# Sorting 12500 edges inside a graph kernel: records moved by scatters in place of one-hot products, and one-hots compared in 16 bits

## The chip, the cores and the metric

The kernel runs on one core of a Trainium2 chip. The time is device microseconds of one execution, and the kernel before was timed three times.

## The reference, cut to what matters

The input is 10000 node vectors of 512 numbers and 12500 edges (`src`, `dst`). A graph layer forms, for every edge, an attention score from two numbers of its end nodes, takes a softmax over the edges with the same `src`, and adds up the weighted vectors of the `dst` nodes; splines and an expert layer follow.

```
e = leaky_relu(s[row] + t[col])
m = segment_max(e, row);  ex = exp(e - m[row])
att = ex / segment_sum(ex, row)[row]
agg = segment_sum(att[:, None] * h[col], row)
```

The kernel wants the edges in order of `row`, so that a segment is a run of neighbours. The sort that brings them into that order is what changes here; what it must deliver is a table of 12544 places (98 tiles of 128), each with the row, the column and the score `s[row] + t[col]` of the edge that belongs there.

## The kernel before, in words

The kernel is a row of stages with barriers between them: node statistics and the scores `s` and `t` (`node_phase`), the sort (`sort_phase`), softmax, gathering of edges, a carry stage, the long layer stage, and the experts. Each `nc.Block()` holds one program per engine (TensorE, VectorE, ScalarE, GpSimd, SyncE), ordered by semaphores alone, and ends with a barrier over the engines. Each engine works through its own list in order; SyncE (SP) issues plain transfers from its queue, GpSimd (POOL) issues those with an index per record.

The sort has three blocks. An edge sits at lane p of tile t (partition p, column t of a 128 x 98 table); its row number is split into `high` (of 128) and `low`.

1. **One-hots and histogram** (lines 362 to 452). VectorE compares a ramp with `low` and `high` of rows (lines 404, 406) and of columns (408, 410), so that `one_low` has 128 and `one_high` 80 columns for every tile. From the two of the rows TensorE adds up a histogram over all edges (line 442); VectorE copies it (414) and, with two more products, makes from it the first place of each row (`start`).
2. **Ranks** (lines 455 to 531). For each tile TensorE makes its histogram (475), turns its one-hots (480) and looks up, by products (489, 490), the first place of each edge's row and the two parts of its score. VectorE adds the histogram to a running one (523), picks the looked-up numbers of the tile before with accumulating operations (512 and 514, which read a product from PSUM), and counts the earlier edges of the same row within the tile (527, which reads two tables from SBUF). SyncE meanwhile stores zeros into `slot_dram`, for a later stage: eight stores in all, one in the first block, five in the second, two in the third (`clear`, line 357).
3. **Moving** (lines 535 to 591). Place is `first + rank`, split into tile and lane (553 to 561). For each of 98 tiles VectorE makes a one-hot of the lane, one of the tile, and the score laid on the lane's (567 to 570); ScalarE lays row and column on it (546); TensorE adds the product of the two into one PSUM table of 98 x 384 (585), in four rotating buffers. VectorE copies the table to `c.sorted` (575). Then comes the barrier, and the softmax stage starts with a store of the sorted rows (741).

Elsewhere in the kernel GpSimd issues indexed transfers already: gathers of edge vectors (line 802), and scatters of results and of 8-byte records (1151, 1153, 1556). Lines 826 and 828 are two VectorE operations on weights that run beside the gathers.

Of the kernel before, what the change touches and what calls it, by code (L numbers as in the profile page):

```python
# [5 lines left out]
P = 128  # L6
N_NODES, D, N_EDGES = 10000, 512, 12500
CH = D // P
NT = 80
NP = NT * P  # L10
LT = -(-N_NODES // P)
ET = 98
# [21 lines left out]
def wide(ap, shape):  # L34

    return ap.broadcast_to(shape)


def past(v):


    return max(v, 0) if isinstance(v, int) else v
# [262 lines left out]

def sort_phase(nc, m, c, row, col, base_w, spline_w, slot_dram, meta_dram):


    U = 2
    with ExitStack() as ctx:  # L310
# [3 lines left out]
        natf = m.sb("natf", [ET, 2, P])  # L314
        payload = m.sb("payload", [P, 3, ET])
        rc, score = payload[:, 0:2, :], payload[:, 2, :]
        rci = m.sb("rci", [P, 2, ET], I32)
# [16 lines left out]
        first = m.sb("first", [P, ET])  # L334
        pos = m.sb("pos", [P, ET])
        posi = m.sb("posi", [P, ET], I32)
        poshi = m.sb("poshi", [P, ET], I32)
        pos_tile = m.sb("pos_tile", [P, ET])
        pos_lane = m.sb("pos_lane", [P, ET])
        B3 = 4  # L340
        tile_hot = [m.sb(f"tile_hot{b}", [P, ET]) for b in range(B3)]
        lane_hot = [m.sb(f"lane_hot{b}", [P, P]) for b in range(B3)]
        values = [m.sb(f"values{b}", [P, 3, P]) for b in range(B3)]
        psC = m.ps("psC", [P, NT])
# [3 lines left out]
        psG = [m.ps(f"psG{b}", [P, 3, NT]) for b in range(U)]  # L348
        psV = m.ps("psV", [ET, 3, P])
        step = m.sem("step")  # L350
# [4 lines left out]
        def clear(sp, first, end):  # L355
            for e in range(first, end, 2):
                sp.dma_start(slot_dram.rearrange("(n p) d -> p n d", p=P)[:, e * ST:(e + 2) * ST, :],
                             wide(cleared[:, :].unsqueeze(1), [P, 2 * ST, 2 * D])).then_inc(blank_stored, 16)
# [3 lines left out]
        with nc.Block() as block:  # L362
            turned, counted, summed = m.sem("turned"), m.sem("counted"), m.sem("summed")

# [19 lines left out]
            def _(dve):  # L384
# [4 lines left out]
                for b in range(U):  # L389
# [13 lines left out]
                dve.wait_ge(split_ready, 1)  # L403
                dve.tensor_tensor(one_low[:, 0, :, :], wide(c.iota_f[:, :].unsqueeze(1), [P, ET, P]),
                                  wide(low[:, 0, :].unsqueeze(2), [P, ET, P]), ALU.is_equal)
                dve.tensor_tensor(one_high[:, :, 0, :], wide(c.iota_f[:, 0:NT].unsqueeze(1), [P, ET, NT]),
                                  wide(high[:, 0, :].unsqueeze(2), [P, ET, NT]), ALU.is_equal).then_inc(step, 1)
                dve.tensor_tensor(one_low[:, 1, :, :], wide(c.iota_f[:, :].unsqueeze(1), [P, ET, P]),
                                  wide(low[:, 1, :].unsqueeze(2), [P, ET, P]), ALU.is_equal)
                dve.tensor_tensor(one_high[:, :, 1, :], wide(c.iota_f[:, 0:NT].unsqueeze(1), [P, ET, NT]),  # L410
                                  wide(high[:, 1, :].unsqueeze(2), [P, ET, NT]), ALU.is_equal)

# [42 lines left out]
        with nc.Block() as block:  # L455
            hist_done, hot_turned, hots_ready, looked_up, added = (
                m.sem(s) for s in ("hist_done", "hot_turned", "hots_ready", "looked_up", "added"))
            picked = m.sem("picked")

# [44 lines left out]
            @block.sync  # L504
            def _(sp):
                clear(sp, 2, 12)

            @block.vector
            def _(dve):
                def pick(t, b):  # L510
# [5 lines left out]
                                             accum_out=score[:, at]).then_inc(picked, 1)  # L516

                def tile(t, b):
                    at = bass.ds(t, 1)
                    dve.wait_ge(hist_done, t + 1)  # L520
                    dve.wait_ge(added, t)
                    dve.wait_ge(looked_up, t)
                    dve.tensor_tensor(running[:, 1 - b, 0, :], running[:, b, 0, :], psH[b], ALU.add).then_inc(added, 1)
                    if not (isinstance(t, int) and t == 0):
                        pick(t - 1, 1 - b)

                    dve.scalar_tensor_tensor(junk[:, b, 0:P], rowb[:, at, :].squeeze(1), rc[:, 0, at], c.after[:, :],
                                             ALU.is_equal, ALU.mult, accum_out=rank[:, at])

                turns(dve, tile)  # L530
                dve.wait_ge(looked_up, ET)
                pick(ET - 1, 1)


        with nc.Block() as block:
            place_ready, lane_ready, values_ready, hot_ready, moved, all_moved = (
                m.sem(s) for s in ("place_ready", "lane_ready", "values_ready", "hot_ready", "moved", "all_moved"))
            s3 = m.sem("s3")

            @block.scalar  # L540
            def _(act):
                def tile(t, b):
                    act.wait_ge(lane_ready, t + 1)
                    act.wait_ge(moved, past(t - B3 + 1))
                    for j in range(2):
                        done = act.activation(values[b][:, j, :], lane_hot[b][:, :], ACT.Copy, scale=payload[:, j, bass.ds(t, 1)])
                    done.then_inc(values_ready, 1)

                turns(act, tile, B3)

            @block.vector
            def _(dve):
                dve.tensor_tensor(pos[:, :], first[:, :], rank[:, :], ALU.add).then_inc(s3, 1)
                dve.wait_ge(s3, 1)
                dve.tensor_copy(posi[:, :], pos[:, :]).then_inc(s3, 1)
                dve.wait_ge(s3, 2)
                dve.tensor_scalar(poshi[:, :], posi[:, :], 7, None, ALU.logical_shift_right).then_inc(s3, 1)
                dve.wait_ge(s3, 3)
                dve.tensor_copy(pos_tile[:, :], poshi[:, :]).then_inc(s3, 1)
                dve.wait_ge(s3, 4)  # L560
                dve.scalar_tensor_tensor(pos_lane[:, :], pos_tile[:, :], -float(P), pos[:, :], ALU.mult, ALU.add).then_inc(place_ready, 1)
                dve.wait_ge(place_ready, 1)

                def tile(t, b):
                    at = bass.ds(t, 1)
                    dve.wait_ge(values_ready, past(t - B3 + 1))
                    dve.tensor_scalar(lane_hot[b][:, :], c.iota_f[:, :], pos_lane[:, at], None, ALU.is_equal).then_inc(lane_ready, 1)
                    dve.wait_ge(moved, past(t - B3 + 1))
                    dve.tensor_scalar(tile_hot[b][:, :], c.iota_f[:, 0:ET], pos_tile[:, at], None, ALU.is_equal)
                    dve.tensor_scalar(values[b][:, 2, :], c.iota_f[:, :], pos_lane[:, at], score[:, at],  # L570
                                      ALU.is_equal, ALU.mult).then_inc(hot_ready, 1)

                turns(dve, tile, B3)
                dve.wait_ge(all_moved, 1)
                dve.tensor_copy(c.sorted[:, :, :], psV[:, :, :])

            @block.tensor
            def _(pe):

                pe.matmul(psV[:, :, :], zeros_row(c)[:, 0:ET], zeros_row(c)[:, :], start=True, stop=False)  # L580

                def tile(t, b):
                    pe.wait_ge(values_ready, t + 1)
                    pe.wait_ge(hot_ready, t + 1)
                    pe.matmul(psV[:, :, :], tile_hot[b][:, :], values[b][:, :, :], start=False, stop=False).then_inc(moved, 1)

                turns(pe, tile, B3)
                pe.matmul(psV[:, :, :], zeros_row(c)[:, 0:ET], zeros_row(c)[:, :], start=False, stop=True).then_inc(all_moved, 1)

            @block.sync  # L590
            def _(sp):
                clear(sp, 12, NEXP)
                sp.wait_ge(blank_stored, 16 * (1 + NEXP // 2))

# [1088 lines left out]
def build(nc, x, row, col, wt, a2, base_w, spline_w, switch_w, switch_b, expert_w, expert_b, out):  # L1683
    with ExitStack() as ctx:
# [3 lines left out]
        c.ones, c.ident, c.tri, c.after = (m.sb(s, [P, P]) for s in ("ones", "ident", "tri", "after"))  # L1688
        c.swdge = m.sem("swdge", 2 + 2 + 2 + 4 + 4 + ST)
        c.st = m.sb("st", [P, 2, NT])  # L1690
# [24 lines left out]
        part_dram = nc.dram_tensor("part_dram", [EP + P, D], F32, kind="Internal").ap()  # L1715
        slot_dram = nc.dram_tensor("slot_dram", [NSLOT, 2 * D], F32, kind="Internal").ap()
        meta_dram = nc.dram_tensor("meta_dram", [NSLOT, 2], F32, kind="Internal").ap()
        c.scale, c.unscale = m.sb("scale", [P, 1]), m.sb("unscale", [P, 1])
        c.slot_write, c.slot_prob = m.sb("slot_write", [P, FT], U32), m.sb("slot_prob", [P, FT])
        c.weights_loaded, c.experts_loaded = m.sem("weights_loaded", NPC), m.sem("experts_loaded", 3)  # L1720
        with ExitStack() as whole:

            memory = lambda name, numbers: [whole.enter_context(nc.sbuf_tensor(f"{name}{n}", [P, 4, D], F32)) for n in numbers]
            c.weights = memory("weights", range(EARLY))
            sort_phase(nc, m, c, row, col, base_w, spline_w, slot_dram, meta_dram)
            c.weights += memory("weights", range(EARLY, NPC))
# [43 lines left out]
```

## Time and profile before

| | us |
|---|---|
| median of 3 runs (2944.84 to 2962.8) | 2950.72 |
| the profiled execution | 2952.28 |
| its span, first to last instruction | 2950.5 |
| sort, first two blocks and what stands ahead of them (123 to 272) | 149.0 |
| sort, third block (272 to 341) | 69.0 |

The span is the time between the first and the last instruction of the profiled execution; what lies around it is 1.8 us. A row of the timeline gives the start within the span, the duration, the engine, the line of the kernel, the operation, what it writes and reads, and in brackets the idle time ahead and what ended it.

### The profile page before, as it was taken

Reading aid. Unit: us, or ns where it says so; the run is one execution under the profiler, and the core shown is the slowest. Engines: PE = TensorE matmul, PEld = TensorE weight load, DVE = VectorE, ACT = ScalarE, POOL = GpSimd, SP = SyncE. Lnnn points to the kernel's source line nnn. Section 1 sums busy time; section 2 is a strip of 40 time slices with the busy share of each in tenths; the row PEclk is TensorE's granted clock in tenths of the full one; section 3 lists DMA queues with packets and bytes.
Section 4 is the critical chain, followed back from the end, with each engine's and each line's share of the span. In section 5 each row is a group of like instructions: output and inputs, shape, how many; then the busy total and the mean of one; then the engine's idle time right before and its main releaser. Section 6 shows DMA issues by size and latency. Waiting matters only on the chain. (4 is left out here: it accounts for less than half of the span.)

```text
span 2950.5 us, 45468 instructions
## 1 busy us (share of the span) xinstructions
PE 2666.0 (90%) x12914; PEld 1384.2 (47%) x12914; DVE 2272.7 (77%) x5011; ACT 1475.1 (50%) x2392; POOL 885.8 (30%) x1066
## 2 busy tenths in 40 slices
PE   8689745559999999999999999999999999949997
PEld 7667312224444444444444444444444444424443
DVE  7899778757777777777777777777777777737885
ACT  4425634455555555666655556655555556511110
POOL 5500088612222222222222222222222222214444
PEclk6579867779999999999999999999999999979999
DMA  5698467611111111111111111111111111039997
GB/s 184 208 363 324 177 238 260 232 38 33 54 52 49 53 50 53 53 53 53 53 53 50 48 47 47 41 43 41 41 39 41 38 39 39 33 122 301 274 294 202
DMA packets 227052, 325.66 MB, mean 110 GB/s; under 512 B 125899, under 2 KB 126321, under 8 KB 225584
## 3 DMA queue, kind: packets, MB, share of 16 engines
q1 hardware_dynamic: 191088, 233.94, 25.0%
q0 software_dynamic: 35904, 91.03, 9.3%
q8 instruction: 24, 0.39, 0.1%
q14 instruction: 36, 0.29, 0.0%
HBM read 158.19 MB, written 164.01 MB: 109 GB/s over the span
## 5 line engine op out<-in xcount | busy, mean ns | idle before, releaser
L1201 PE MATMUL l_ps_out<-weights,l_f_hi 128*128 128x512 f16 x5056 | 1505.0, 379 | 0.0
L1201 PE MATMUL l_ps_out<-weights,l_f_lo 128*128 128x512 f16 x2528 | 958.6, 379 | 0.0
L1201 PEld LDWEIGHTS l_ps_out<-weights,l_f_hi 128*128 128x128 f16 x5056 | 495.1, 98 | 562.2 <-issue 1.3
L1252 ACT ACTIVATE work<-l_ps_agg,g_mid 128x512 f32<-128x512 f32 x316 | 201.1, 694 | 541.1 <-PE l_ps_agg L1193 541.1
L1160 POOL TENSOR_SCALAR l_ve<-l_mv 128x1 f32<-128x1 f32 x79 | 35.0, 442 | 1195.0 <-DVE l_mv L1437 1195.0
L1201 PEld LDWEIGHTS l_ps_out<-weights,l_f_lo 128*128 128x128 f16 x2528 | 247.5, 98 | 298.8 <-issue 0.8
L1278 ACT CAST l_f_hi<-work 128x1024 f16<-128x1024 f32 x158 | 166.8, 1056 | 255.1 <-DVE work L1333 255.1
L1586 PE MATMUL x_ps_y<-x_w_hi,x_hT 128*128 128x512 f16 x768 | 238.7, 382 | 25.8 <-issue 11.0
L904 PE MATMUL e_ps<-e_normal,e_weight 128*128 128x512 f32 x196 | 116.8, 761 | 106.7 <-issue 80.2
L1409 DVE SCALAR_TENSOR_TENSOR l_f_lo<-weights,l_f_hi 128x512 f16<-128x512 f32 x79 | 54.7, 692 | 203.6 <-ACT l_f_hi L1305 203.6
L1266 ACT ACTIVATE l_side<-l_ps_agg,g_mid 128x512 f16<-128x512 f32 x316 | 202.6, 707 | 0.0
L1338 DVE TENSOR_TENSOR l_f_lo<-work,l_f_hi 128x1024 f16<-128x1024 f32 x158 | 193.1, 1222 | 5.7 <-ACT l_f_hi L1278 0.2
L1326 DVE TENSOR_TENSOR work<-work 128x1024 f32<-128x1024 f32 x158 | 192.8, 1221 | 2.8 <-ACT work L1273 2.8
L1333 DVE TENSOR_TENSOR work<-work 128x1024 f32<-128x1024 f32 x158 | 193.5, 1225 | 0.6
L1327 DVE TENSOR_TENSOR work<-work 128x1024 f32<-128x1024 f32 x158 | 192.9, 1221 | 0.0
L1201 PE MATMUL l_ps_out<-spare,l_f_hi 128*128 128x512 f16 x632 | 187.8, 379 | 0.0
L1258 ACT ACTIVATE work<-work,g_mid 128x1024 f32<-128x1024 f32 x158 | 185.9, 1177 | 0.1
L1272 ACT ACTIVATE work<-work 128x1024 f32<-128x1024 f32 x158 | 169.4, 1072 | 8.4 <-DVE work L1322 2.5
L1273 ACT ACTIVATE work<-work 128x1024 f32<-128x1024 f32 x158 | 167.0, 1057 | 0.0
L1602 ACT ACTIVATE x_w_hi<-g_expert_w,x_scale 128x1024 f16<-128x1024 f32 x32 | 35.0, 1141 | 257.1 <-DVE x_scale L1635 257.1
L1556 POOL DMA_INDIRECT out<-x_o,x_write x96 | 99.8, 1040 | 164.6 <-DVE x_o L1657 120.5
L1151 POOL DMA_INDIRECT slot_dram<-work,l_place x79 | 83.3, 1054 | 218.3 <-DVE l_place L1396 205.0
(296 smaller groups left out, 4463.3 us busy)
## 6 DMA issues: line engine op xcount, KB each, us to landing
slot_dram<-s_cleared SPq DMA_DIRECT2D x8, 6144.0 KB, 36.1
part_dram<-e_part SPq DMA_DIRECT2D x98, 256.0 KB, 3.3
x_x<-slot_dram SPq DMA_DIRECT2D x96, 256.0 KB, 4.6
n_x<-in_x SPq DMA_DIRECT2D x80, 256.0 KB, 2.8
work<-in_x SPq DMA_DIRECT2D x79, 256.0 KB, 2.5
out<-weights SPq DMA_DIRECT2D x79, 256.0 KB, 2.0
g_expert_w<-in_expert_w SPq DMA_DIRECT2D x16, 1024.0 KB, 7.1
weights<-in_spline_w SPq DMA_DIRECT2D x8, 1024.0 KB, 25.2
```

The source lines that it names most:

```text
L1201: mm = pe.matmul(ps_out[b][:, :], lhs[b][:, f, cols], split_rows(c, rhs, ch, f), start=first and f == fs[0] and ch == 0 and part == 0, sto ...
L1252: done = act.activation(y[g][:, j, :], flat(ps_agg[b]), ACT.Abs, bias=c.mid[:, 2 * g + j:2 * g + j + 1], scale=20.0)
L1258: act.activation(y[g][:, :, :], y[g][:, :, :], ACT.Abs, bias=c.mid[:, HB:HB + 1]).then_inc(y_ready, 1)
L1266: done = act.activation(side[g][:, j, :], flat(ps_agg[b]), ACT.Sign, bias=c.mid[:, 2 * g + j:2 * g + j + 1], scale=20.0)
L1272: act.activation(a2[q][:, :, :], a[q][:, :, :], ACT.Square)
L1273: act.activation(b2[q][:, :, :], b1[q][:, :, :], ACT.Square, scale=2.0).then_inc(sq_ready, 1)
L1278: act.copy(f_hi[b][:, 2 * g:2 * g + 2, :], b2[g][:, :, :]).then_inc(hi_ready, 1)
L1326: dve.tensor_tensor(a2[q][:, :, :], a[q][:, :, :], a2[q][:, :, :], ALU.mult).then_inc(a3_ready, 1)
L1327: dve.tensor_tensor(b2[q][:, :, :], b1[q][:, :, :], b2[q][:, :, :], ALU.mult).then_inc(b3_ready, 1)
L1333: dve.tensor_tensor(b2[q][:, :, :], b2[q][:, :, :], a2[q][:, :, :], ALU.subtract).then_inc(n_ready, 1)
L1338: dve.tensor_tensor(f_lo[b][:, at, :], b2[g][:, :, :], f_hi[b][:, at, :], ALU.subtract).then_inc(lo_ready, 1)
L1586: g = pe.matmul(ps_y[j % 3][:, :], hT[q][:, CH * low + ch, :], rhs[h][:, ch, :], start=ch == 0 and part == 0, stop=ch == CH - 1 and part == 2)
```

## The change

In the first block, low and high parts are written twice side by side as bf16 numbers (`twice`), the ramp is copied to bf16, and the four comparisons read them as pairs of neighbours. In the second block, `payload` keeps the three numbers of an edge side by side; after every second tile VectorE adds `first + rank` of two tiles into an integer `pos`, and GpSimd issues one indexed transfer for each tile, which writes 128 records of 12 bytes to their sorted rows in DRAM. SyncE stores all seven remaining blocks of zeros there, waits for all 98 scatters, and loads the sorted table; VectorE copies it to `c.sorted` in the order that the softmax stage reads. The third block is gone.

```diff
-        payload = m.sb("payload", [P, 3, ET])
+        payload = m.sb("payload", [P, ET, 3])
+        twice = m.sb("twice", [P, 2, 2, ET, 2], BF16)
+        ramp = m.sb("ramp", [P, P], BF16)
...
-                dve.tensor_tensor(one_low[:, 0, :, :], wide(c.iota_f[:, :].unsqueeze(1), [P, ET, P]),
-                                  wide(low[:, 0, :].unsqueeze(2), [P, ET, P]), ALU.is_equal)
...
+                dve.tensor_copy(ramp[:, :], c.iota_f[:, :])
+                for which, value in enumerate((low, high)):
+                    done = dve.tensor_copy(twice[:, which, :, :, :], wide(value[:, :, :].unsqueeze(3), [P, 2, ET, 2]))
+                done.then_inc(twice_ready, 1)
+                dve.wait_ge(twice_ready, 1)
+
+                def hot(out, n, which, j):
+                    return dve.tensor_tensor(out.rearrange("p t (a b) -> p t a b", b=2),
+                                             wide(ramp[:, 0:n].rearrange("p (a b) -> p a b", b=2).unsqueeze(1), [P, ET, n // 2, 2]),
+                                             wide(twice[:, which, j, :, :].unsqueeze(2), [P, ET, n // 2, 2]), ALU.is_equal)
+
+                hot(one_low[:, 0, :, :], P, 0, 0)
+                hot(one_high[:, :, 0, :], NT, 1, 0).then_inc(step, 1)
+                hot(one_low[:, 1, :, :], P, 0, 1)
+                hot(one_high[:, :, 1, :], NT, 1, 1)
...
             @block.sync
             def _(sp):
-                clear(sp, 2, 12)
+                clear(sp, 2, NEXP)
+                sp.wait_ge(scattered, 16 * ET)
+                sp.dma_start(moved[:, :, :].rearrange("t p j -> t (p j)"),
+                             sorted_dram.rearrange("(t p) j -> t (p j)", p=P)).then_inc(sorted_loaded, 16)
+                sp.wait_ge(blank_stored, 16 * (1 + NEXP // 2))
+
+            @block.gpsimd
+            def _(pool):
+                for t in range(ET):
+                    if t % 2 == 0:
+                        pool.wait_ge(pos_ready, t // 2 + 1)
+                    pool.nop(nofuse=True)
+                    pool.indirect_dma_start(sorted_dram, bass.IndirectOffsetOnAxis(pos[:, t:t + 1], 0), payload[:, t, :], None,
+                                            bounds_check=EP - 1, oob_is_err=False).then_inc(scattered, 16)
+                pool.wait_ge(scattered, 16 * ET)
...
+                def place(t):
+                    two = bass.ds(t, 2)
+                    dve.wait_ge(picked, t + 2)
+                    dve.wait_ge(ranked, t + 2)
+                    dve.tensor_tensor(pos[:, two], first[:, two], rank[:, two], ALU.add).then_inc(pos_ready, 1)
...
                     dve.scalar_tensor_tensor(junk[:, b, 0:P], rowb[:, at, :].squeeze(1), rc[:, 0, at], c.after[:, :],
-                                             ALU.is_equal, ALU.mult, accum_out=rank[:, at])
+                                             ALU.is_equal, ALU.mult, accum_out=rank[:, at]).then_inc(ranked, 1)
+                    if b == 0 and not (isinstance(t, int) and t == 0):
+                        place(t - 2)
...
+                place(ET - 2)
+                dve.wait_ge(sorted_loaded, 16)
+                dve.tensor_copy(c.sorted[:, :, :].rearrange("t j p -> t p j"), moved[:, :, :])
```

The whole third block, lines 535 to 591, with its ScalarE, VectorE and TensorE programs, is deleted, and its two zero stores are among the seven above.

## Rows read from the trace of the kernel before

**Rows 1.** The page: busy time, share of span and instructions by engine.

```profile
PE 2666.0 (90%) x12914; PEld 1384.2 (47%) x12914; DVE 2272.7 (77%) x5011; ACT 1475.1 (50%) x2392; POOL 885.8 (30%) x1066
```

**Rows 2.** Windows: stretch, length, busy time by engine, TensorE clock, DMA share, GB/s.

```profile
123.00:272.00 149.00, 109.72 (x790) 89.08 (x790) 134.20 (x714) 36.42 (x98) 1.70 (x5) 0.79 0.82 327
272.00:341.00 69.00, 66.65 (x200) 33.38 (x200) 65.02 (x300) 62.08 (x196) 0.00 (x0) 0.98 0.46 182
```

**Rows 3.** Timeline (start, duration, engine, line), one-hots and start of the histogram.

```profile
133.24 13.23 DVE L404 TENSOR_TENSOR s_one_low<-g_iota_f,s_low 128x12544 bf16<-128x12544 f32 x1
146.38 8.32 DVE L406 TENSOR_TENSOR s_one_high<-g_iota_f,s_high 128x7840 bf16<-128x7840 f32 x1
...
154.76 1.43 PE L442 MATMUL s_psC<-s_one_high,s_one_low 128*128 128x80 bf16 x18 [23.53 <-DVE s_one_high L406]
...
175.99 0.23 DVE L414 COPY s_count<-s_psC 128x80 f32<-128x80 f32 x1
```

**Rows 4.** Timeline of VectorE: first add, tile 2's rank, the loop's last row.

```profile
179.91 0.24 DVE L523 TENSOR_TENSOR s_running<-s_running,s_psC 128x80 f32<-128x80 f32 x1 [0.56 <-PE s_psC L475]
...
183.84 0.35 DVE L527 SCALAR_TENSOR_TENSOR s_junk<-s_rowb,s_payload,g_after 128x128 f32<-128x128 int32 x1
...
271.88 0.08 DVE L514 DVE_READ_ACCUMULATOR s_junk<-s_psG,s_one_high 128x1 f32 x1
```

**Rows 5.** Timeline: first and last operation of the third block, first store of softmax.

```profile
272.29 0.26 DVE L553 TENSOR_TENSOR s_pos<-s_first,s_rank 128x98 f32<-128x98 f32 x1 [0.33 <-PEq L455]
...
340.53 0.56 DVE L575 COPY g_sorted<-s_psV 98x384 f32<-98x384 f32 x1 [2.69 <-PE s_psV L588]
...
342.99 0.35 SPq L741 DMA_DIRECT2D row_dram<-g_sorted  x1
```

**Rows 6.** Groups by form (busy us, mean ns): two-input VectorE operations of the layer stage.

```profile
L1333 DVE TENSOR_TENSOR work<-work 128x1024 f32<-128x1024 f32 x158 | 193.5, 1225 | 0.6
...
L1344 DVE TENSOR_TENSOR l_f_hi<-l_f_hi,l_side 128x1024 f16<-128x1024 f16 x158 | 108.3, 685 | 0.0
```

**Rows 7.** One line's instructions, lines 1153 and 802: duration ns min/median/max.

```profile
L1153 POOL DMA_INDIRECT meta_dram<-l_meta,l_place x79: 966/989/1960, 734.1 to 2624.4; - x79
...
  issue: 24.1, 79
...
L802 POOL DMA_INDIRECT e_got<-in_x,e_index x98: 942/948/3108, 368.1 to 564.9; - x98
```

**Rows 8.** Timeline of VectorE and GpSimd, 372 to 380 us, in the gathers.

```profile
372.74 2.29 DVE L826 TENSOR_TENSOR weights<-weights 128x2048 f32<-128x2048 f32 x1 [7.00 <-ACT spare L926]
375.06 2.29 DVE L828 SCALAR_TENSOR_TENSOR weights<-weights 128x2048 f32<-128x2048 f32 x1
...
373.39 2.45 POOL L802 DMA_INDIRECT e_got<-in_x,e_index  x1 [0.30 <-issue]
...
378.48 0.95 POOL L802 DMA_INDIRECT e_got<-in_x,e_index  x1 [0.30 <-issue]
```

**Rows 9.** Groups by line (busy us, mean ns): the rank operation, the gathers.

```profile
L527 DVE SCALAR_TENSOR_TENSOR s_junk<-s_rowb,s_payload,g_after 128x128 f32<-128x128 f32 x88 | 30.5, 347 | 0.0
...
L802 POOL DMA_INDIRECT e_got<-in_x,e_index x98 | 127.5, 1301 | 28.0 <-issue 24.7 <-POOL e_index L795 2.4 <-DVE e_mv L857 0.9
```

**Rows 10.** DMA issues: engine, operation, count, KB each, median us to landing.

```profile
slot_dram<-s_cleared SPq DMA_DIRECT2D x8, 6144.0 KB, 36.1
...
n_x<-in_x SPq DMA_DIRECT2D x80, 256.0 KB, 2.8
...
meta_dram<-l_meta,l_place POOLq DMA_INDIRECT x79, 2.3
```

**Rows 11.** Windows, as rows 2: the ranking loop's first half; the first gathers.

```profile
180.00:225.00 45.00, 44.22 (x334) 38.74 (x331) 40.76 (x324) 17.79 (x48) 0.00 (x0) 0.94 1.01 400
...
365.00:370.00 5.00, 0.04 (x1) 0.00 (x0) 0.59 (x3) 3.39 (x3) 2.99 (x11) 0.50 1.02 431
```

**Rows 12.** One tile's landings: the gathers issued from 366 to 371 us.

```profile
DMA to landing us min/median/max: 6.9/7.5/7.6
```

More of the change, by code:

```diff
@@ L303, in _, with sort_phase @@
             scores(NT // 2 - 1, 1)
-def sort_phase(nc, m, c, row, col, base_w, spline_w, slot_dram, meta_dram):
+def sort_phase(nc, m, c, row, col, base_w, spline_w, slot_dram, meta_dram, sorted_dram):
     U = 2
@@ L314, in sort_phase @@
         natf = m.sb("natf", [ET, 2, P])
-        payload = m.sb("payload", [P, 3, ET])
-        rc, score = payload[:, 0:2, :], payload[:, 2, :]
+        payload = m.sb("payload", [P, ET, 3])
+        rc, score = payload[:, :, 0:2].rearrange("p t j -> p j t"), payload[:, :, 2]
+        twice = m.sb("twice", [P, 2, 2, ET, 2], BF16)
+        ramp = m.sb("ramp", [P, P], BF16)
         rci = m.sb("rci", [P, 2, ET], I32)
@@ L334, in sort_phase @@
         first = m.sb("first", [P, ET])
[L335 to L343, printed above, removed]
+        pos = m.sb("pos", [P, ET], U32)
+        moved = m.sb("moved", [ET, P, 3])
         psC = m.ps("psC", [P, NT])
@@ L348, in sort_phase @@
         psG = [m.ps(f"psG{b}", [P, 3, NT]) for b in range(U)]
-        psV = m.ps("psV", [ET, 3, P])
         step = m.sem("step")
@@ L362, in sort_phase @@
         with nc.Block() as block:
-            turned, counted, summed = m.sem("turned"), m.sem("counted"), m.sem("summed")
+            turned, counted, summed, twice_ready = m.sem("turned"), m.sem("counted"), m.sem("summed"), m.sem("twice_ready")
             @block.sync
@@ L403, in _ @@
                 dve.wait_ge(split_ready, 1)
-                dve.tensor_tensor(one_low[:, 0, :, :], wide(c.iota_f[:, :].unsqueeze(1), [P, ET, P]),
-                                  wide(low[:, 0, :].unsqueeze(2), [P, ET, P]), ALU.is_equal)
[L406 to L411, printed above, removed]
+                dve.tensor_copy(ramp[:, :], c.iota_f[:, :])
[11 more added lines that the diff above has]
+                hot(one_high[:, :, 1, :], NT, 1, 1)
                 dve.wait_ge(counted, 1)
@@ L457, in sort_phase @@
                 m.sem(s) for s in ("hist_done", "hot_turned", "hots_ready", "looked_up", "added"))
-            picked = m.sem("picked")
+            picked, ranked, pos_ready = m.sem("picked"), m.sem("ranked"), m.sem("pos_ready")
+            scattered, = swdge(c, 1)
+            sorted_loaded = m.sem("sorted_loaded")
             def turns(eng, tile, buffers=U):
@@ L532, in _ @@
                 pick(ET - 1, 1)
[L535 to L593, printed above, removed]
@@ L1688, in build @@
         c.ones, c.ident, c.tri, c.after = (m.sb(s, [P, P]) for s in ("ones", "ident", "tri", "after"))
-        c.swdge = m.sem("swdge", 2 + 2 + 2 + 4 + 4 + ST)
+        c.swdge = m.sem("swdge", 1 + 2 + 2 + 2 + 4 + 4 + ST)
         c.st = m.sb("st", [P, 2, NT])
@@ L1716, in build @@
         slot_dram = nc.dram_tensor("slot_dram", [NSLOT, 2 * D], F32, kind="Internal").ap()
+        sorted_dram = nc.dram_tensor("sorted_dram", [EP, 3], F32, kind="Internal").ap()
         meta_dram = nc.dram_tensor("meta_dram", [NSLOT, 2], F32, kind="Internal").ap()
@@ L1724, in build @@
             c.weights = memory("weights", range(EARLY))
-            sort_phase(nc, m, c, row, col, base_w, spline_w, slot_dram, meta_dram)
+            sort_phase(nc, m, c, row, col, base_w, spline_w, slot_dram, meta_dram, sorted_dram)
             c.weights += memory("weights", range(EARLY, NPC))
```

## The prediction

> **What bounds the kernel now.** I began with the page: TensorE is busy for 90% of the span [rows 1], but that share comes from the long layer stage and says nothing of the sort. So I cut the span into stages [rows 2]. The sort lies in 123 to 341 us; in its last part, 272 to 341 us, TensorE, VectorE and ScalarE are all busy nearly throughout and GpSimd (POOL in the rows) does nothing. Nothing else of the program runs beside the sort but stores of zeros, and the next stage begins only behind a barrier after line 575. Each microsecond off the sort's chain is therefore one off the span. Three stretches of that chain are touched.
>
> First, the one-hots. VectorE writes four of them back to back; TensorE's histogram needs only the first two (lines 404, 406) and starts at 154.76, 21.52 us after line 404 starts. Line 414 takes the counts at 175.99 [rows 3], so the histogram sets the end there, and lines 408 and 410 lie beside it. Second, the ranking loop: 98 tiles between the first running add at 179.91 and the last accumulator read at 271.96, 0.94 us a tile, VectorE full [rows 4]. Third, the moving: lines 553 to 575, 272.29 to 341.09 [rows 5], 68.8 us, all of which the change takes away.
>
> **One-hots.** The four comparisons get 16-bit operands throughout. For the gain I read two two-input operations of one shape: 1225 ns in f32 and 685 ns in f16 for 1024 columns [rows 6]. With the fixed part out, that is half the time an element. Half of 13.23 + 8.32 is 10.8 us. Added ahead are a copy of the ramp (128 columns; line 414's 80 took 0.23 [rows 3]) and two copies of 392 columns (line 575's 384 took 0.56 [rows 5]), 1.35 us together. TensorE starts 12.1 instead of 21.5 us after 133.24: 9.4 us earlier. The later two comparisons end near 156, while the histogram, whose work is the same, ends near 166, so they stay hidden. Bounds: a gain of 9.4, or, if the pairs aren't taken two at a time, a loss of 1.35. I take the gain.
>
> **Removed.** The moving stretch goes with its 98 products, 196 ScalarE and 294 VectorE operations, and one barrier. Instead POOL issues 98 scatters within the ranking loop. In the two blocks POOL's queue held nothing, so nothing is late behind it; its next work is a memset behind the stage's end.
>
> **Cadence of the scatters.** This is the term that decides, and the sort of before has no such row; later stages do. A scatter of 128 records of 8 bytes (line 1153) takes 966 ns at least and 989 in the median, with 24.1/79 = 0.30 us of idle issue before each; a gather takes 942 at least [rows 7]. Left alone, I take 0.97 + 0.30 = 1.27 us. Beside VectorE it can be longer: the gather issued at 373.39, while line 826 (two inputs from SBUF, 372.74 to 375.03) ran, took 2.45 us and ended 0.81 after that operation; the one at 378.48, with VectorE quiet, took 0.95 [rows 8]. So an issue waits, soon after its start, until such an operation ends. In the ranking loop only line 527 has two wide SBUF inputs, 0.347 us [rows 9]; 523, 512 and 514 take one input from PSUM. It covers about a third of each 1.02 us tile, with about 0.2 us left on average: 0.07 more. **1.34 us beside the loop, 1.27 after it.** Bounds: 1.25 throughout (942 + 0.30), and 1.60 throughout: the 98 gathers averaged 1.301 amid much longer VectorE operations [rows 9]. My value lies near the lower end since 0.347 us is far shorter than line 826's 2.29.
>
> The Trainium skill (SBUF — State Buffer, "Who interferes with whom") holds that VectorE's tensor_tensor takes only the read side of the shared ports while descriptor generation needs the write side, so that it does not hold such a DMA up. By that the cadence would be 1.27 throughout; the issue of 2.45 us speaks against it.
>
> **VectorE and TensorE in the loop.** 49 adds of two columns and their waits come in. One costs between 0.08 (an accumulator read) and 0.24 us (line 523's 80 columns) [rows 4]; I take 0.16. Their waits are for work queued two operations earlier, so they hardly stop; behind each stand the next running add and TensorE's wait for it. A tile becomes 1.02 us, still quicker than 1.34: POOL now sets the end, and this lies beneath it. Were scatters quicker than 1.02, the loop would bound again.
>
> **SP.** Two of the seven zero stores move forward from the third block. One of 6144 KB takes 15.7 us at 400 GB/s [rows 10, 11], so seven from 170.5 end near 281. The new load of the sorted records stands behind them in SP's queue, but waits for the scatters until past 300: 20 us of cover, no cost.
>
> **The sum.** First add 179.91 - 9.4 = 170.5. The first pair's place follows tile 2's line 527, 184.19 before [rows 4], plus 0.16 and 0.15 to start: 4.6 after the first add, so the first scatter is issued at 175.1. VectorE ends its 98 tiles at 170.5 + 92.05 + 7.8 = 270.4. In those 95.3 us go 71 scatters, then 26 intervals of 1.27: last issue 175.1 + 95.1 + 33.0 = 303.2. Landing 2.3 [rows 10] gives 305.5; the load (147 KB; 256 KB took 2.8, kept [rows 10]) 308.3; the copy, as line 575, 308.9. Before it was 341.09: **32.2 us less**. The 1.9 us from there to SP's next store [rows 5] stay, and the later stages only move; TensorE idles from 270, but what follows it has few matmuls that wait on others anyway. The profiled execution took 2952.28 us, 1.56 above the median of 2950.72. 2952.3 - 32.2 = **2920 us**, 1.0% under that median. With 1.25 throughout it is 2952.3 - 39.2 = 2913; with 1.60, 2947.
>
> **Rivals.**
> - *The one-hots stay at one element a time.* For: no row has a 16-bit operation that reads one operand repeatedly. Against: each innermost pair is adjacent in all three operands. Price 9.4 + 1.35: 2931 us. Chance 0.12. The Trainium skill (Vector Engine (DVE) Microarchitecture Reference, section 5.1) says that two elements per partition do run at the doubled rate, while one element read 16 times ran at the single one; no run here shows either yet.
> - *VectorE holds up no scatter.* This is the rule weighed above, as a mechanism of this kernel: line 527 never delays an issue, 97 intervals of 1.27 instead of 71 of 1.34 and 26 of 1.27, 5 us less: 2915. For: line 1153's median is within 23 ns of its least [rows 7]. Against: [rows 8]. Chance 0.14.
> - *VectorE holds scatters up much more*, since its loop has no idle time. At 1.60 beside the loop 60 fit in, then 37 at 1.27, 143 us instead of 128: 2935. For: the gathers' mean. Against: the end of one operation sufficed at 375.03, though the next one (line 828, also with two SBUF inputs) began 0.03 us later [rows 8]. Chance 0.14.
> - *The zero stores throttle the scatters; slower.* The DMA engines are full from 180 on (share 1.01 [rows 11]) and stay so until 281. The gathers issued from 368 on, with the engines as full [rows 11], took 7.5 us to land [rows 12]. If POOL could have only three such in flight, each would cost 2.5: 42 scatters by 281, 55 more intervals of 1.27, last issue at 350.5, copy done at 356.1, 15 us later than before: 2967. It decides from a mean cadence of 1.65 on (32.2/97 above 1.32), where nothing is gained. Against: the gathers from 368 on were issued every 1.25 us all the same. Chance 0.08.
>
> **How the numbers follow.** The forecast, POOL-bound with doubled one-hots, has 0.52 and would lie between 2913 and 2927. The range runs from 2910 (all lower ends and a few us of scatter between runs) to 2946, which takes in the first three rivals and nearly the upper cadence; the slower rival and part of the tails stay out. One per cent, about the least that can be told here from no change, is 29.5 us: 2921.2. Under it lie some six tenths of the forecast (0.32), nearly all of the second rival (0.13) and a little of the others (0.03): faster 0.48. Slower by over 1% needs a mean cadence of 1.96; I give 0.05, mostly the last rival. Within 1%: 0.47.
>
> **What would show it.** Lines of one_low near 6.7 us and one_high near 4.2; the histogram starting near 145 and the counts taken near 166.6. Issues on POOL every 1.27 to 1.34 us from about 175 to 303, longer when line 527 is under way, with the ranking loop done near 270. A short wait of SP for the last scatter, then the load and the copy, near 309. I am wrong if VectorE, not POOL, ends last; if issues stretch with the DMA share instead of with VectorE; or if the moved zero stores still hold SP when the scatters are in.

## The result, and the profile after

The changed kernel takes 2947.34 us (median of 20 runs; the profiled execution 2947.14) against 2957.62 us for the kernel before (20 runs): ratio 0.9966, 95% interval 0.9956 to 0.9976. That is some 10 us less, where 32 were forecast, and just above the upper end of the range. The forecast of 2920 started from 2952.3 us; the twenty executions of the kernel before lie 5 us higher, so of the 27 us between 2920 and 2947.34, 5 are the base and 22 the change.

Nearly every step up to the last scatter came as forecast. The timeline of the changed kernel (start, duration, engine, line):

```profile
134.09 6.69 DVE L405 TENSOR_TENSOR s_one_low<-s_ramp,s_twice 128x12544 bf16<-128x12544 bf16 x1
140.70 4.24 DVE L405 TENSOR_TENSOR s_one_high<-s_ramp,s_twice 128x7840 bf16<-128x7840 bf16 x1
...
144.99 3.91 PE L443 MATMUL s_psC<-s_one_high,s_one_low 128*128 128x80 bf16 x28 [13.86 <-DVE s_one_high L405]
...
165.59 0.24 DVE L415 COPY s_count<-s_psC 128x80 f32<-128x80 f32 x1 [9.90 <-PE s_psC L443]
...
174.86 1.31 POOL L521 DMA_INDIRECT sorted_dram<-s_payload,s_pos  x1 [45.73 <-DVE s_pos L539]
...
299.64 0.97 POOL L521 DMA_INDIRECT sorted_dram<-s_payload,s_pos  x1 [0.30 <-issue]
```

Against [rows 3] each one-hot takes half its time, and the counts are taken 10.4 us earlier. The first scatter is issued at 174.86 (forecast 175.1), the last at 299.64 (303.2). What follows is another matter. SyncE's queue in the same trace, and the copy it feeds:

```profile
133.99 170.39 SPq L351 DMA_DIRECT2D slot_dram<-s_cleared  x8
306.01 13.20 SPq L511 DMA_DIRECT2D s_moved<-sorted_dram  x1
335.13 0.33 SPq L708 DMA_DIRECT2D row_dram<-g_sorted  x1
...
332.86 0.54 DVE L560 COPY g_sorted<-s_moved 98x384 f32<-98x384 f32 x1 [62.23 <-DMA s_moved<-sorted_dram]
```

SP's waits (total, times, longest, us):

```profile
SPq L456 <- DMA slot_dram<-s_cleared: 13.2, 1, 13.2
...
SPq L511 <- DMA sorted_dram<-s_payload,s_pos: 1.6, 1, 1.6
```

SP is busy issuing zero stores until 304.38, then waits only 1.6 us for the scatters (L511). Its load of the sorted records (L511) needs 13.2 us to be issued, behind it SP waits another 13.2 us for the last stores (L456), and the copy comes at 332.86 instead of 308.9. The next stage's first store leaves at 335.13, 7.9 us before that of [rows 5]. Windows show why (stretch, length, busy time by engine, TensorE clock, DMA share, GB/s):

```profile
180.00:270.00 90.00, 88.09 (x617) 72.67 (x615) 85.25 (x668) 32.71 (x88) 68.65 (x71) 1.00 1.04 270
305.00:320.00 15.00, 0.00 (x0) 0.00 (x0) 0.00 (x0) 0.00 (x0) 0.00 (x0) 0.50 1.02 415
320.00:324.00 4.00, 0.00 (x0) 0.00 (x0) 0.00 (x0) 0.00 (x0) 0.00 (x0) 0.50 0.41 155
324.00:332.00 8.00, 0.00 (x0) 0.00 (x0) 0.00 (x0) 0.00 (x0) 0.00 (x0) 0.50 0.06 27
```

While the scatters run, the DMA engines are as full as in [rows 11] but move 270 GB/s instead of 400. From 305 on, with the scatters issued, it is 415. The backlog takes until 320, and from 324 to 332 a share of 0.06 is still at work, one engine of sixteen: the slowest engine sets the end.

**Theory.** The scatters slow the zero stores by a third; the load stands behind them in SP's queue, and the block waits for them besides. **Rivals:** it is only the order in the queue; reading fresh records back is slow by itself; the stores hold up the scatters; the move gains nothing at all. Times below "from the sort's start" count from SP's first load of the stage (s_nat, 128.04 us before, 127.97 after) to the next stage's row_dram: 214.95 us before, 207.16 after.

### The profile page after: what moved, and what is told of

It is laid out like the page before. It is cut to its first block and busy times, and to the rows that moved or that the text cites. A ratio compares the mean times of both kernels' runs of the same rounds, so it can differ in the third digit from the quotient of the medians.

```text
span 2945.3 us, 44125 instructions
## 1 busy us (share of the span) xinstructions
PE 2609.6 (89%) x12714; PEld 1355.7 (46%) x12714; DVE 2192.2 (74%) x4764; ACT 1413.0 (48%) x2196; POOL 987.2 (34%) x1164
```

## The experiments

**1, 2. Each half alone.** The kernel before with the 16-bit one-hots; the changed kernel with the old ones.

```diff
-dve.tensor_tensor(one_low[:, 0, :, :], wide(c.iota_f...
+dve.tensor_copy(ramp[:, :], c.iota_f[:, :])
...
```

> The kernel before with the 16-bit one-hots alone; scatters, zero stores and the moving block stay as before. Theory A (zero stores set the end of the changed sort: the scatters slow them from 405 to 262 GB/s, and the load of the sorted records stands behind them on SP's queue): the count copy comes at about 165.6 instead of 175.99, all that follows moves by the same 10.4 us, ratio about 0.9965, the whole gain of the change. Rival B (the read-back of freshly scattered 12-byte records is slow by itself): the same here, 10.4 us. If the ratio is near 1, the changed kernel's gain comes from elsewhere.

> The changed kernel with the old f32 one-hots: scatters alone. Theory A: the second block starts near 179.9, the zero stores of that block with it, 44 MB at 262 GB/s while the scatters go (to about 311), the rest at 405; the copy of the sorted records near 343 against 341.09 before: ratio 1.000 to 1.002, no gain from the scatters. Rival B: scatters done at 311, the load 27 us later: the same 343. If it is faster by 1% the forecast was right on the scatters and the one-hots cost it.

One-hots alone: 2943.2 us, ratio 0.9958 [0.9942, 0.9974]. Scatters alone: 2958.69, ratio 1.0005 [0.9996, 1.0015]. So the one-hots bring all of the gain and the scatters none. With the one-hots alone (timeline):

```profile
130.00 0.40 SPq L369 DMA_DIRECT2D s_nat<-in_row  x1
...
135.99 6.69 DVE L413 TENSOR_TENSOR s_one_low<-s_ramp,s_twice 128x12544 bf16<-128x12544 bf16 x1
...
333.77 0.35 SPq L750 DMA_DIRECT2D row_dram<-g_sorted  x1
```

203.8 us from the sort's start, 11.2 less than before. With the scatters alone, SP's queue and two windows:

```profile
135.89 182.14 SPq L349 DMA_DIRECT2D slot_dram<-s_cleared  x8
319.15 13.75 SPq L502 DMA_DIRECT2D s_moved<-sorted_dram  x1
348.77 0.33 SPq L699 DMA_DIRECT2D row_dram<-g_sorted  x1
```

```profile
146.00:180.00 34.00, 18.62 (x102) 9.96 (x102) 32.77 (x6) 0.00 (x0) 0.00 (x0) 0.50 0.81 335
...
200.00:220.00 20.00, 19.54 (x137) 16.12 (x137) 19.23 (x150) 7.07 (x19) 15.12 (x17) 1.00 1.05 250
```

218.7 us from this sort's start at 130.07, 3.7 more than before; 11.2 less and 3.7 more make about the 7.8 less of the whole change. The rate beside the scatters is as low as in the changed kernel. That the one-hots' gain passes through the late stores has its reason in the first window: seven of the eight stores are issued behind the block with the one-hots, and with the old ones the DMA engines run dry ahead of that (share 0.81), so the later block shifts the stores' end too.

**3, 4. Three of the eight stores in the node stage**, in nine pieces of 2 MB, in the changed kernel and, as a control, in the kernel before.

```diff
 for b in range(U):
+    if b == U // 2:
+        sp.dma_start(slot_n[:, bass.ds(k * 4, 4), :], wide(c.cleared[:, :].unsqueeze(1), [P, 4, 2 * D]))...
...
-clear(sp, 0, 2)
+clear(sp, 6, 8)
...
-clear(sp, 2, NEXP)
+clear(sp, 8, NEXP)
```

> The changed kernel, but three of the eight zero stores (18.9 MB) go into the node stage in nine pieces of 2 MB, one store stands in the sort's first block, four in the second. Theory A: four stores at 262 GB/s last 96 us and are through near 267, before the last scatter at 300.6; the load then lands 3 us after the last scatter and the copy starts near 306 instead of 332.9: 27 us less than the changed kernel, ratio to before about 0.988, if the node stage is not slowed by its stores (its DMA share is 0.58). Rival B: the load still takes 27 us after the last scatter, copy near 330, ratio about 0.996 as the changed kernel.

> The kernel before with the same three zero stores in the node stage: the control of the run before this one. Theory A and rival B: in the kernel before the stores are hidden (they end near 304, the sort at 341), so nothing is gained: ratio 1.000 within 0.2%. A gain here would say that stores in the sort cost something also without scatters; a loss, that the node stage pays for them.

2934.81 us, ratio 0.9927 [0.9911, 0.9944]; the control 2967.8, ratio 1.004 [1.0027, 1.0054]: 33 us between them, against 10 between the two kernels as they stand. The node stage became 9 to 12 us longer (s_nat at 139.79 and 137.30), which both pay, and which the expected ratios (0.988 and 1.000) leave out. In the changed kernel:

```profile
139.79 0.40 SPq L367 DMA_DIRECT2D s_nat<-in_row  x1
...
315.39 0.35 SPq L516 DMA_DIRECT2D s_moved<-sorted_dram  x1
318.07 0.56 DVE L566 COPY g_sorted<-s_moved 98x384 f32<-98x384 f32 x1 [34.89 <-DMA s_moved<-sorted_dram]
325.34 0.34 SPq L714 DMA_DIRECT2D row_dram<-g_sorted  x1
```

The load now takes 2.7 us from issue to the copy: reading fresh records back is not slow. From start to copy the sort takes 178.3 us, against 212.5 before (340.53 less 128.04): 34.2 less, where the forecast had 32.2. But row_dram leaves 7.3 us behind the copy, not 2.3; run 11 takes that up.

**5. Records padded to 64 bytes.** Why do 128 small records slow a stream of 4 KB packets?

```diff
-payload = m.sb("payload", [P, ET, 3])
+payload = m.sb("payload", [P, ET, 16])
...
+pool.memset(payload[:, :, :], 0.0).then_inc(padded, 1)
...
-sorted_dram = nc.dram_tensor("sorted_dram", [EP, 3], F32, kind="Internal").ap()
+sorted_dram = nc.dram_tensor("sorted_dram", [EP, 16], F32, kind="Internal").ap()
```

> The changed kernel with records padded from 12 to 64 bytes in DRAM (the load reads 803 KB instead of 150 KB, the scatters write 64 bytes for each edge). It asks why the zero stores fall from 405 to about 262 GB/s while the scatters run. If it is the small record (a 12-byte piece of DRAM costs its DMA engine more than a 64-byte one): the stores run at 380 to 405 GB/s between 200 and 250 us, their last issue ends near 260 instead of 304, the load is issued near 306 and is in within 4 us, the copy of the sorted records falls from 332.9 to 308 to 311, and the kernel takes 2921 to 2928 us. If every scatter costs the DMA engines its time whatever its record is (its packets and its semaphore writes): 240 to 290 GB/s there as before, the copy at 330 to 336, 2944 to 2951 us. If bytes count, slower than 262 GB/s: the copy past 336, 2950 us or more.

2924.45 us, ratio 0.9897 [0.9874, 0.992]: the missing 20 us, from the size of a record alone. The window and timeline of this kernel:

```profile
180.00:270.00 90.00, 88.50 (x622) 73.25 (x622) 85.36 (x668) 32.94 (x89) 68.67 (x71) 1.00 1.02 374
```

```profile
302.26 0.35 SPq L514 DMA_DIRECT2D s_moved<-sorted_dram  x1
307.50 0.56 DVE L563 COPY g_sorted<-s_moved 98x384 f32<-98x384 f32 x1 [36.10 <-DMA s_moved<-sorted_dram]
312.27 0.33 SPq L711 DMA_DIRECT2D row_dram<-g_sorted  x1
```

374 GB/s instead of 270, with as many scatters and more bytes written (370 between 200 and 250 us, a little under what was expected). So neither their bytes nor their number is the cost. The record grew in SBUF and in DRAM together, so the run does not tell at which end the small size costs. The larger load takes 5.2 us from issue to copy, against 2.7 in run 3.

**6. The load on ScalarE's queue**, the block's wait for the stores kept.

```diff
-    sp.wait_ge(scattered, 16 * ET)
-    sp.dma_start(moved[:, :, :].rearrange("t p j -> t (p j)"),
...
+    act.wait_ge(scattered, 16 * ET)
+    act.dma_start(moved[:, :, :].rearrange("t p j -> t (p j)"),
...
```

> The changed kernel with the load of the sorted records on ScalarE's DMA queue instead of behind the zero stores on SP's; the block still waits for all stores. Theory (the stores set the end, the queue order only decides where the wait shows): the load is issued near 306 us without the 13.2 us of blocked issue and the copy falls from 332.9 to 308 to 318, but the next stage's first transfer (335.1) stays within 3 us, and the kernel takes 2944 to 2950 us. Rival (it was the queue order alone, the stores would have been out in time): the first transfer of the next stage falls to 312 to 320 and the kernel to 2925 to 2933 us.

2945.59 us in a single execution. The queue's order is not the loss:

```profile
307.23 0.60 ACTq L507 DMA_DIRECT2D s_moved<-sorted_dram  x1
313.60 0.56 DVE L560 COPY g_sorted<-s_moved 98x384 f32<-98x384 f32 x1 [42.84 <-DMA s_moved<-sorted_dram]
335.20 0.35 SPq L708 DMA_DIRECT2D row_dram<-g_sorted  x1
```

The copy is 19 us earlier and row_dram where it was, since the block still waits for the last store.

**7. Seven stores behind the load**, so that the scatters run alone.

```diff
-clear(sp, 2, NEXP)
 sp.wait_ge(scattered, 16 * ET)
 sp.dma_start(moved[:, :, :]...
+clear(sp, 2, NEXP)
```

> The changed kernel with seven of the eight zero stores issued after the load of the sorted records, so that nothing but the scatters uses the DMA engines beside them. Theory (POOL's issue sets the scatters' pace, the stores do not): scatters 1.25 to 1.29 us apart from 175 to 300 us, the last landed by 303, load issued there and in within 4 us, copy of the records at 304 to 307. Then 44 MB of stores at 405 to 415 GB/s hold the block till 410 to 420, and the kernel takes 3020 to 3035 us. Rival (the stores held the scatters as well): the scatters come 0.95 to 1.15 us apart and the copy falls to 275 to 295.

3022.02 us in a single execution. Window, then timeline:

```profile
180.00:270.00 90.00, 88.63 (x624) 73.28 (x623) 85.23 (x666) 33.11 (x89) 68.68 (x71) 1.00 0.03 2
```

```profile
301.55 0.97 POOL L521 DMA_INDIRECT sorted_dram<-s_payload,s_pos  x1 [0.30 <-issue]
304.09 0.33 SPq L510 DMA_DIRECT2D s_moved<-sorted_dram  x1
304.46 81.82 SPq L351 DMA_DIRECT2D slot_dram<-s_cleared  x7
307.27 0.54 DVE L560 COPY g_sorted<-s_moved 98x384 f32<-98x384 f32 x1 [35.11 <-DMA s_moved<-sorted_dram]
```

From the first scatter (176.81) to the last they are (301.55 - 176.81)/97 = 1.286 us apart, as in the changed kernel, (299.64 - 174.86)/97: the stores have no part in the pace. Packets of the stores' queue (q1) and the scatters' (q0), their MB and share of 16 engines, first in the kernel before from 185 to 225 us, with stores alone:

```profile
q1 hardware_dynamic: 3977, 16.16, 101.6%
```

In the changed kernel from 180 to 270 us, with both:

```profile
q1 hardware_dynamic: 5954, 24.13, 101.2%
q0 software_dynamic: 2238, 0.11, 2.6%
```

In this run over the same 90 us, with scatters alone:

```profile
q0 software_dynamic: 2245, 0.11, 2.4%
```

The scatters' own packets take 2.4% of the engines' time alone and 2.6% beside the stores. What grows is the stores' packets of 4 KB, from 164 ns each (16 engines, 40 us, 101.6%, over 3977) to 245 (16, 90 us, 101.2%, over 5954). So the third of the rate that is lost, more than ten times the scatters' own share, is not time that their packets hold the engines; it is time by which the packets beside them get longer.

**8. Two of the eight stores in the edge stage**, as twelve pieces of 1 MB.

```diff
 def step(g, k, h, ok):
+    if 1 <= g <= 12:
+        sp.dma_start(slot_n[:, 72 + 2 * (g - 1):72 + 2 * g, :], wide(c.cleared[:, :].unsqueeze(1), [P, 2, 2 * D]))...
...
-clear(sp, 2, NEXP)
+clear(sp, 2, NEXP - 4)
```

> The changed kernel with the last two of the eight zero stores cut into twelve pieces of 1 MB that SP issues in the edge stage (a piece at the head of the groups 1 to 12), where the profile shows 208 to 260 GB/s. Theory (only the stores hold the end of the sort): the six that are left are out by 255 to 265 us, the load is issued at 305 to 307 and is in within 4 us, the copy falls from 332.9 to 306 to 310 and the next stage's first transfer from 335.1 to 309 to 317; the edge stage gets longer by 0 to 6 us; 2920 to 2933 us. Rival (the edge stage has no room for 12.6 MB beside its gathers): it gets longer by 15 to 30 us and the kernel takes 2938 to 2955 us. Rival (the read-back of fresh records is slow in itself): the copy stays past 318.

2924.14 us, ratio 0.9906 [0.9877, 0.9935], with 12-byte records as in the change. The copy falls to 307.55. Windows of 220 us of the edge stage, in this kernel and then in the changed one, at the same distance from row_dram to within 0.5 us:

```profile
340.00:560.00 220.00, 117.58 (x196) 48.15 (x197) 176.78 (x417) 89.01 (x122) 172.25 (x217) 0.71 0.84 299
```

```profile
360.00:580.00 220.00, 118.14 (x196) 48.18 (x197) 176.73 (x417) 89.62 (x123) 172.28 (x217) 0.71 0.71 243
```

The extra 12.6 MB fit into the DMA engines' room there (share 0.84 instead of 0.71), with every engine's busy time the same to within 1 us.

**9, 10. Records of 16 and of 32 bytes**, as run 5 with 4 and 8 numbers.

```diff
-sorted_dram = nc.dram_tensor("sorted_dram", [EP, 16], F32, kind="Internal").ap()
+sorted_dram = nc.dram_tensor("sorted_dram", [EP, 4], F32, kind="Internal").ap()
```

> The changed kernel with records of 16 bytes (12 and 4 of padding) instead of 12. With 12 bytes the stores beside the scatters ran at 254 to 300 GB/s between 180 and 300 us, with 64 bytes at 367 to 403 GB/s between 180 and 270 us. If the loss goes by whether a record lies across a boundary of 16, 32 or 64 bytes (12-byte records do, 16-byte ones at multiples of 16 don't): 360 to 405 GB/s, the copy of the records at 307 to 312 us, 2920 to 2930 us. If it goes by whether a record fills a whole piece of 32 or 64 bytes: 250 to 300 GB/s, the copy at 325 to 336 us, 2940 to 2951 us.

> The changed kernel with records of 32 bytes. If 32 bytes are a whole piece for the memory: the rate of 64-byte records or better (365 to 405 GB/s between 180 and 270 us), the copy at 307 to 311 us, 2920 to 2930 us. If only 64 bytes are: 250 to 310 GB/s, the copy at 320 to 336 us, 2936 to 2951 us.

A single execution each: 2922.75 and 2925.11 us. The windows with 16 bytes, then with 32:

```profile
180.00:270.00 90.00, 86.77 (x613) 72.14 (x612) 84.32 (x669) 32.44 (x87) 68.71 (x70) 1.00 1.04 332
```

```profile
180.00:270.00 90.00, 88.67 (x624) 73.24 (x623) 85.24 (x667) 33.15 (x90) 68.68 (x71) 1.00 1.02 372
```

270, 332, 372 and 374 GB/s for 12, 16, 32 and 64 bytes. 32 bytes are as good as 64, which speaks for pieces of 32 bytes that a record either fills or doesn't. Run 9's rate lies between both expectations, so neither alignment alone nor whole pieces alone accounts for it; that alignment explains a part and a half-filled piece still costs is a reading that no run separates. 16 bytes already bring nearly the whole time, since the stores then end just about when the scatters do (copy at 311.68).

**11. Without POOL's own wait for the scatters**, on run 5's kernel.

```diff
-pool.wait_ge(scattered, 16 * ET)
```

> The kernel with 64-byte records, without POOL's own wait for the scatters at the end of the block (SP's wait ahead of the load still holds the block). In the runs whose sort ended early the next stage's first transfer came 4.8 to 7.1 us after the copy (307.50 and 312.27 with 64-byte records) instead of 2.3, and POOL's drain at the end of the block lies there, 8.06 us long behind that wait (302.44 to 310.50). If the drain takes a fixed time from the last scatter's issue: it begins at 301 and ends near 309.2, the first transfer comes 1.2 to 1.5 us earlier (310.8 to 311.1 where the copy is at 307.5) and the kernel takes 2919 to 2928 us. If the drain waits for the scatters to land in any case: nothing moves by more than 0.5 us.

2923.33 us in a single execution, too few to tell from run 5's 2924.45. POOL's drain at the block's end (duration ns min/median/max, first and last start), in run 5 and then in this one:

```profile
L459 POOLq DRAIN  x1: 8065/8065/8065, 302.4 to 302.4; - x1
```

```profile
L459 POOLq DRAIN  x1: 23392/23392/23392, 287.4 to 287.4; - x1
```

It now begins ahead of the last scatters and ends at 310.8, 8.06 us behind the last one's end (301.77 + 0.97): a fixed time behind the last issue, not behind the landing. row_dram follows at 312.60, 9.9 us behind that end instead of 11.2 (312.27 - 301.11): the 1.3 us forecast. It is this drain, and not the copy, that now ends last in the block: the copy came 1.7 us later than in run 5 (309.23), and row_dram still left 182.6 us from the sort's start instead of 184.0.

**12. 32-byte records and no wait on POOL.**

> The version that the runs before point to: the changed kernel with records of 32 bytes and without POOL's own wait for the scatters. Expected: a store rate of 365 to 376 GB/s between 180 and 270 us, POOL's drain over 8.06 us behind the last scatter, the next stage's first transfer 9.5 to 10.2 us behind the last scatter's end (11.2 with the wait), and a ratio to the kernel before of 0.986 to 0.991, against 0.9966 for the change as it was made. If a single look at each of its parts was luck: 0.993 or more.

2920.51 us, ratio 0.9882 [0.9865, 0.99], with the stores at 372 GB/s between 180 and 270 us. row_dram left 182.5 us from the sort's start (130.08), 32.4 less than before, and 9.9 behind the last scatter's end.

```profile
301.78 0.97 POOL L524 DMA_INDIRECT sorted_dram<-s_payload,s_pos  x1 [0.31 <-issue]
...
307.42 0.54 DVE L562 COPY g_sorted<-s_moved 98x384 f32<-98x384 f32 x1 [34.65 <-DMA s_moved<-sorted_dram]
312.60 0.33 SPq L710 DMA_DIRECT2D row_dram<-g_sorted  x1
```

## Why the prediction was wrong, point by point

- **One-hots: right.** 6.69 and 4.24 us where half of [rows 3] was forecast, counts 10.4 us earlier (9.4 forecast, with copies that took 0.23 and twice 0.36 instead of 1.35 in all). The first rival is out: pairs, one of them read through a repeated operand, ran at twice the rate, 6.69 us for 12544 columns against 13.23. The Trainium skill (Vector Engine (DVE) Microarchitecture Reference, section 5.1) says that two elements per partition do run at the doubled rate; the trace agrees.
- **Cadence: mechanism right, its term too large.** 98 scatters in 174.86 to 299.64 are 1.286 us apart, against 1.34 beside the loop and 1.27 after it, and the last issue came 3.6 us early. The rank operation (line 527 of before, L550 here) does hold an issue that starts while it runs:

```profile
177.63 0.35 DVE L550 SCALAR_TENSOR_TENSOR s_junk<-s_rowb,s_payload,g_after 128x128 f32<-128x128 int32 x1
177.75 1.07 POOL L521 DMA_INDIRECT sorted_dram<-s_payload,s_pos  x1 [0.30 <-issue]
...
207.12 0.35 DVE L550 SCALAR_TENSOR_TENSOR s_junk<-s_rowb,s_payload,g_after 128x128 f32<-128x128 f32 x1
207.22 1.09 POOL L521 DMA_INDIRECT sorted_dram<-s_payload,s_pos  x1 [0.30 <-issue]
```

Both issues end 0.84 us after the operation. In the gathers of before, all 16 issues of over 2 us started under a VectorE operation of 2.3 us with two SBUF inputs and ended 0.81 to 0.83 us after it, so [rows 8] was read rightly. But of the 97 scatters behind the first only 8 take over 1 us; the median is 0.972 and the mean of all 98 0.982: 0.01 us more on average, not 0.07. An issue that begins ahead of the operation, or less than 0.03 us behind its start, is not lengthened, nor is one that begins when some 0.13 us or less of it are left. The first scatter's 1.31 us stay unexplained. The second rival came near with its cadence, but its mechanism (no issue is held) and its time are out. The Trainium skill (SBUF — State Buffer, "Who interferes with whom") has it, marked as inferred, that tensor_tensor does not stall descriptor generation. The gathers under line 826, a tensor_tensor, differ from that (2.45 us instead of 0.95 at 373.39), and the measurement decides.
- **VectorE and TensorE in the loop: right.** The loop ends near 270.4, within the scatters.
- **SP: the step that failed.** "20 us of cover, no cost" put the stores' end at 281, by one store's bytes over 400 GB/s. That price was taken from stores with no other transfer beside them [rows 11]. With 12-byte records beside them the rate was 270 GB/s from 180 to 270 us, and 20 us of cover became 24 of lateness (copy at 332.86 against 308.9). Runs 3, 5 and 8 took the lateness away in three ways, and the ratio fell from 0.9966 to 0.9927 (where the node stage pays), 0.9897 and 0.9906: 12 to 20 us. Runs 6 and 7 show that it is the stores' end, and not the load or the scatters, that was late.
- **The fourth rival** had the right pair of transfers and the wrong direction: the scatters throttled the stores. I had looked for what full DMA engines do to POOL's issue, and never asked what the scatters, a tiny share of the bytes, do to what fills them. The last clause of the prediction named only the symptom, zero stores that still hold SP.
- **Landing and load:** with the scatters alone (run 7) 2.5 us from the last issue's start to the load and 3.2 from there to the copy, against 2.3 and 2.8: nearly right where the engines are free.
- **"The 1.9 us from there stay": wrong as well, and hidden.** In the changed kernel POOL's drain lies under the stores' lateness. With the stores in time and POOL's wait kept (runs 3, 5, 8 and 10), row_dram leaves 4.8 to 7.3 us behind the copy instead of 2.5, and 29.4 to 30.9 us earlier than before, counted from the sort's start, although one-hots and scatters were ahead of the forecast. Runs 11 and 12 get back some 1.4 us of it. That run 12's 32.4 meets the forecast's 32.2 is luck: its copy ends 3 us earlier than forecast, counted from the sort's start, and the drain takes nearly all of that back.

What a small record does to the packets beside it is open. The Trainium skill (DMA: Bandwidth & Descriptors, Specifications) puts the least transfer for the full rate at 512 bytes and says that below it the engine reads, modifies and writes. Small writes do cost the stream beside them here, but most of that is gone at 32 bytes (372 of 400 GB/s); records above 64 bytes were not run. That a partly written piece is read first is a possible reading of 270, 332 and 372; no run shows it. The Trainium skill (DMA: Bandwidth & Descriptors, "Back-pressure in remote DMA") says of transfers between cores that stalled writes also stall the other queues of their engine. The longer store packets here would fit something like it; no run shows a stall.

## What to carry to other kernels

Beside a queue that fills the DMA engines, a new small transfer is priced by what it takes from that queue, not by its own bytes or its own share: read the rate (GB/s) and not only the share, as a full share looked the same at 270 and at 400. Pad scattered records where a full stream runs beside them: it was worth some 20 us here. 32 bytes were enough; with 64 the load of the sorted table took 5.2 us to the copy instead of 3.5 (runs 5 and 10), which only POOL's drain hid. And when work is moved under a cover, ask of each transfer in that cover when it would end if the newcomer slowed it, and who waits for that end in the same queue or at the block's barrier.

## What the runs showed of the hardware

- The rate of a store stream of 4 KB packets beside one scatter of 128 records per 1.29 us: 270, 332, 372, 374 GB/s for records of 12, 16, 32 and 64 bytes, at a DMA share of 1.02 to 1.04 each time. With 12 bytes a store's packet takes 245 ns instead of 164, and the scatters' own packets 2.6% of the engines.
- An indexed transfer's issue on POOL that starts 0.06 us or more behind the start of a VectorE operation with two SBUF inputs, and while that runs, ends 0.81 to 0.85 us after the operation where that is later than its own 0.97 us (a gather's 0.95): 8 scatters of the changed kernel and 16 gathers of the kernel before.
- POOL's drain at the end of the block with the scatters took 8.06 us in the changed kernel and in runs 3 and 5 to 10, where it followed their landing, and ended 8.06 us behind the last issue's end in run 11, where it did not.
- One DMA engine of sixteen ended its part of the stores some 8 us behind the others (share 0.06 from 324 to 332).
